# Scores of a head pair: two half-row matmuls, or two full-row matmuls against queries padded with zeros

### Which function is being tuned?

```python
q = rope((x @ Wq).reshape(B, S, 32, 64).transpose(0, 2, 1, 3))
k = rope((x @ Wk).reshape(B, S, 8, 64).transpose(0, 2, 1, 3))
v = (x @ Wv).reshape(B, S, 8, 64).transpose(0, 2, 1, 3)
k, v = repeat(k, 4, axis=1), repeat(v, 4, axis=1)
scores = einsum('bhqd,bhkd->bhqk', q, k) / sqrt(64.)
probs = softmax(where(causal, scores, -max))
x = layernorm(x + einsum('bhqk,bhkd->bhqd', probs, v) @ Wo)
gate, up = silu(qlinear(x, wq_gate, s_gate)), qlinear(x, wq_up, s_up)
x = layernorm(x + qlinear(gate * up, wq_down, s_down))
```

### What does the change do?

The queries of a pair are kept twice, in `qA` with rows 64 to 127 zero and in `qB` with rows 0 to 63 zero. Both score matmuls of a pair then read all 128 rows of `kT`. The zeros are written once, at the start. The last operation of the rotation, one add over 128 partitions, becomes two adds over 64. The buffers behind `qT` move by 4 KB.

```diff
-        qT = [at(f"qT{i}", L_ + 12 * KB + i * 2 * KB, NO, BF16) for i in range(2)]
...
+        qA = [at(f"qA{i}", L_ + 12 * KB + i * 2 * KB, NO, BF16) for i in range(2)]
+        qB = [at(f"qB{i}", L_ + 16 * KB + i * 2 * KB, NO, BF16) for i in range(2)]
...
-        def dve_rope_out(v, r, dst, sin, w):
+        def dve_rope_mid(v, r, sin, w):
             sh = Sh[r % 2][:].rearrange("p (s c) -> p s c", c=w)
             v.wait_ge(s_rope, 3 * r + 1)
             v.tensor_tensor(sh, sh, sin, ALU.mult).then_inc(s_rope, 1)
             v.wait_ge(s_rope, 3 * r + 3)
-            v.tensor_tensor(dst, T1[r % 2][:], Sh[r % 2][:], ALU.add).then_inc(s_rd, 1)
...
             if p >= 2:
                 v.wait_ge(s_s, NU * (p - 1))
-            dve_rope_out(v, 16 + 2 * p + b, qT[p % 2][:, b * 512:(b + 1) * 512], sin, 128)
+            r, cs = 16 + 2 * p + b, slice(b * 512, (b + 1) * 512)
+            dve_rope_mid(v, r, sin, 128)
+            v.tensor_tensor(qA[p % 2][0:64, cs], T1[r % 2][0:64, :], Sh[r % 2][0:64, :], ALU.add).then_inc(s_qa, 1)
+            v.tensor_tensor(qB[p % 2][64:128, cs], T1[r % 2][64:128, :], Sh[r % 2][64:128, :],
+                            ALU.add).then_inc(s_rd, 1)
...
+            for i in range(2):
+                v.memset(qA[i][64:128, :], 0.0).then_inc(s_zero, 1)
+                v.memset(qB[i][0:64, :], 0.0).then_inc(s_zero, 1)
...
             if u == 0 or u == 6:
+                t.wait_ge(s_zero, 4)
+                t.wait_ge(s_qa, 2 * p + b + 1)
                 t.wait_ge(s_rd, 16 + 2 * p + b + 1)
             for i, kc in enumerate(kcs):
                 for e in range(2):
                     mm = t.matmul(Ps[n % 2][:, e * 512 + i * w: e * 512 + (i + 1) * w],
-                                  kT[64 * e:64 * e + 64, gp * S + kc * 128: gp * S + (kc + 1) * 128],
-                                  qT[p % 2][64 * e:64 * e + 64, b * 512 + lo * 128:(b + 1) * 512],
+                                  kT[:, gp * S + kc * 128: gp * S + (kc + 1) * 128],
+                                  (qA, qB)[e][p % 2][:, b * 512 + lo * 128:(b + 1) * 512],
                                   start=True, stop=True)
```

More of the change, by code:

```diff
@@ L136, in build_program @@
         Wq = [at(f"Wq{i}", L_ + i * 4 * KB, 2048, BF16) for i in range(3)]
-        qT = [at(f"qT{i}", L_ + 12 * KB + i * 2 * KB, NO, BF16) for i in range(2)]
[L138 to L141, removed]
+        qA = [at(f"qA{i}", L_ + 12 * KB + i * 2 * KB, NO, BF16) for i in range(2)]
+        qB = [at(f"qB{i}", L_ + 16 * KB + i * 2 * KB, NO, BF16) for i in range(2)]
+        Sh = [at(f"Sh{i}", L_ + 20 * KB + i * 2 * KB, 512, F32) for i in range(2)]
+        T1 = [at(f"T1{i}", L_ + 24 * KB + i * 2 * KB, 512, F32) for i in range(2)]
+        Tr = at("Tr", L_ + 28 * KB, 512, F32)
+        RB = at("RB", L_ + 30 * KB, 512, F32)
         Xb = at("Xb", L_, ND * NO, BF16)
@@ L170, in build_program @@
             sem(n) for n in ("one", "k", "v", "q", "vcp", "rope", "rd"))
+        s_qa, s_zero = sem("qa"), sem("zero")
         s_s, s_e, s_m, s_pv, s_nt, s_norm = (sem(n) for n in ("s", "e", "m", "pv", "nt", "norm"))
@@ L289, in dve_kv @@
                 dve_rope_in(v, r, Bk[j][:], cos, 512)
-                dve_rope_out(v, r, kT[:, j * S + nb * 512: j * S + (nb + 1) * 512], sin, 512)
+                dve_rope_mid(v, r, sin, 512)
+                v.tensor_tensor(kT[:, j * S + nb * 512: j * S + (nb + 1) * 512], T1[r % 2][:], Sh[r % 2][:],
+                                ALU.add).then_inc(s_rd, 1)
             for b in range(2):
```

### Where does the old version spend its time?

One profiled execution on the slowest core, in us unless ns is written; L12 is line 12 of the kernel. 1 busy time (PEld: TensorE's weight loads), 2 busy tenths in 40 slices (PEclk: granted clock), 3 DMA queues, 4 the chain that ended last, 5 costly groups with the idle time before them and its releaser, 6 DMA issues.

```text
span 1599.5 us, 20866 instructions; the slowest of 8 cores (1596.9 to 1599.5 us)
## 1 busy us (share of the span) xinstructions
PE 1519.2 (95%) x7424; PEld 649.6 (41%) x7424; DVE 730.7 (46%) x1261; ACT 398.3 (25%) x460; POOL 101.5 (6%) x182
## 2 busy tenths in 40 slices
PE   4999999999999899899999999999999999999995
PEld 2443333333333344444444444444444444444442
DVE  0354666676666534452235422245222255222387
ACT  0103777777777301511100011000010100101100
POOL 4000000000000000021100011100111000110000
PEclk9999999999999999999999999999999999999998
DMA  9940110101102992067740477720677701777122
GB/s 179 161 71 14 27 27 14 27 14 27 27 1 73 243 159 53 14 107 113 111 66 1 66 112 111 112 35 1 98 111 112 115 1 17 111 112 116 27 106 106
DMA packets 37906, 119.97 MB, mean 75 GB/s; under 512 B 3504, under 2 KB 11824, under 8 KB 35888
## 3 DMA queue, kind: packets, MB, share of 16 engines
q0 software_dynamic: 31776, 98.68, 39.0%
q1 hardware_dynamic: 6032, 19.97, 3.5%
HBM read 208.91 MB, written 8.39 MB: 136 GB/s over the span
## 4 chain that ended last, share of the span: by engine, by line
PE 82%; DVE 7%; issue 5%; ACT 3%; DMA 2%; POOL 0%; DVEq 0%; ACTq 0%; POOLq 0%
PE Bk L537 38%; PE Bk L571 14%; PE Pq L198 7%; PE Bk L451 6%; PE Po L322 5%; PE Ps L305 4%; ACT ExpT L360 3%; PE Bk L182 3%; PE Bk L189 3%; DMA Xf<-x 2%; DVE X L636 1%; DVE Tmp L633 1%; DVE ExpT L378 1%; DVE Stat L486 1%; DVE Sh L258 1%
## 5 line engine op out<-in xcount | busy, mean ns | idle before, releaser
L360 ACT ACTIVATE ExpT<-Ps 128x1024 bf16<-128x1024 f32 (+1 forms) x320 | 296.4, 939 | 100.9 <-PE Ps L305 100.1
L537 PE MATMUL Bk<-Xb,Wu 128*128 128x512 bf16 x1408 | 318.2, 379 | 0.0
L537 PE MATMUL Bk<-Xb,Wg 128*128 128x512 bf16 x1408 | 318.2, 379 | 0.0
L571 PE MATMUL Bk<-Wd,At 128*128 128x512 bf16 x1408 | 304.9, 379 | 1.3 <-DVE Tmp L633 1.3
L604 DVE SCALAR_TENSOR_TENSOR At<-Bk,Su,Gs 128x512 bf16<-128x512 f32 x88 | 66.1, 751 | 443.9 <-PE Bk L537 440.9
L581 ACT ACTIVATE Gs<-Bk,Sg 128x512 bf16<-128x512 f32 x88 | 60.6, 688 | 763.2 <-PE Bk L537 763.2
L571 PEld LDWEIGHTS Bk<-Wd,At 128*128 128x128 bf16 x1408 | 137.6, 98 | 167.9 <-issue 2.2
L537 PEld LDWEIGHTS Bk<-Xb,Wu 128*128 128x128 bf16 x1408 | 137.8, 98 | 165.8
L537 PEld LDWEIGHTS Bk<-Xb,Wg 128*128 128x128 bf16 x1408 | 137.7, 98 | 165.6
L322 PE MATMUL Po<-ExpT,Vst 128*128 128x512 bf16 (+3 forms) x768 | 164.4, 330 | 25.1 <-DVE AoT L395 14.5
L633 DVE TENSOR_TENSOR Tmp<-Bk,SdB 128x512 f32<-128x512 f32 x128 | 88.1, 689 | 89.4 <-PE Bk L571 89.3
(11 more groups left out here) (63 smaller groups left out, 734.4 us busy)
## 6 DMA issues: line engine op xcount, KB each, us to landing
Wg<-wg POOLq DMA_DIRECT2D x44, 512.0 KB, 8.5
Wu<-wu POOLq DMA_DIRECT2D x44, 512.0 KB, 11.2
Wd<-wd POOLq DMA_DIRECT2D x44, 512.0 KB, 5.6
Xf<-x POOLq DMA_DIRECT2D x16, 512.0 KB, 52.7
Wq<-wq POOLq DMA_DIRECT2D x16, 512.0 KB, 5.1
X<-xt SPq DMA_DIRECT2D x4, 2048.0 KB, 30.6
Wo<-wo POOLq DMA_DIRECT2D x4, 2048.0 KB, 25.0
out<-X SPq DMA_DIRECT2D x8, 1024.0 KB, 4.0
```

Source lines behind the costliest of these rows:

```text
L360: a.activation(ExpT[:, (n % R) * 1024:(n % R + 1) * 1024].rearrange("p (e c) -> p e c", c=512)[:, :, 0:w2], Ps[n % 2][:].rearrange("p (e c ...
L537: mm = t.matmul(out[:], w[:, dc * 128:(dc + 1) * 128], Xb[:, dc * NO + th * 512: dc * NO + (th + 1) * 512], start=(dc == 0), stop=(dc == 15))
L571: mm = t.matmul(Bk[4 + k % 4][:], At[s][:, tt * 128:(tt + 1) * 128], Wd[s][:, fq * 512:(fq + 1) * 512], start=(s == 0), stop=(s == GRP - 1))
```

### How fast was the old version?

| | |
|---|---|
| time, median of 3 runs | 1601.4 us (lowest 1601.22) |
| profiled execution, its own time | 1601.18 us |
| its span (slowest core; all cores) | 1599.5 us (1596.9 to 1599.5) |
| attention stage | about 144.8 to 545 us |
| 320 to 420 us: TensorE busy | 93.09 us |
| 320 to 420 us: VectorE busy | 66.53 us |
| 320 to 420 us: ScalarE busy | 74.86 us |
| granted TensorE clock, 145 to 520 us | 1.00 |
| 170 to 520 us: value matmul waits for `AoT` (L395) | 10.4 us in 14 waits |
| 170 to 520 us: value matmul waits for the mask (L378) | 8.9 us in 14 waits |
| 170 to 520 us: score matmul waits for the exponential (L360) | 5.3 us in 15 waits |

### What happened to the run time?

Change in run time: +1.2%.

The changed kernel takes 1622.1 us (median of 20 runs) against 1601.6 us for the kernel before (median of 20). The ratio is 1.012, with a 95% interval of 1.0103 to 1.0138: slower by 1.2%. Medians of a kernel's time are over all its executions, while the ratios compare only those in which no die shows a lower granted clock; in these the changed kernel took 1620.3 to 1622.2 us (median 1621.6), just above the top of the forecast range, 1621 us.

A forecast was written before the change was run, and what follows sets the result against it. TensorE, VectorE and ScalarE were taken to set the pace in turn over a pair of heads. +0.69 + 0.20 - 0.12 = +0.77 us per pair, over 15 pairs +11.5 us, gave 1612.5 us; range 1604 to 1621 us.

The forecast's parts named there:

- The rival that adds over 64 partitions take half the time: Split adds take half the time in SBUF only, and narrow units' gains reach the end: not slower, about 1600 us.
- The first term: VectorE's chain from normalization to unit 5's mask: the split add puts in 0.69 us per pair.
- The second term: Start of a pair, where ScalarE sets the pace: second scores come 0.20 us later, delaying exponential, mask and normalization.
- The third term: Units 6 to 15, TensorE's pace: full rows cost 0.21 us more but save both gaps; -0.12 us per pair.
- the narrow units: Units not 512 wide: gain 0.06 to 0.11 us each, but only lengthen TensorE's waits for ScalarE or VectorE.
- The strongest way to over 2% slower: The 0.11 us gaps belong to semaphore waits and stay: adds 34 us, about 1647 us; slower by over 2% had 0.07.

### Why was the prediction right about the cause and too low in the size?

The main cause of the loss is the second add that the zero-padded copies need. It stands in VectorE's order ahead of a mask that TensorE waits for, in every pair of heads, and makes that mask 0.83 us later. With the split add alone, and the scores as before, the kernel took 1616.0 us against 1601.9 us (ratio 1.0086 of the whole 1.012). With the changed kernel's mask moved ahead of the adds, and nothing else changed, it took 1602.5 us.

The forecast was +11 us, by 0.77 us in each of 15 pairs; measured were 20 us, and 1.29 us in each of the 14 pairs that can be compared. The second add makes 0.83 us of these, full rows 0.29 us and two added semaphore waits of TensorE 0.17 us.

- **The place was right.** The forecast said that the stretch from the first to the sixth value unit of a pair is VectorE's chain and that the split add lengthens it in full. It did: as a mean over 14 pairs 3.93 us became 4.76 us, and TensorE's wait for the mask went from 0.64 us to 1.31 us. The rival that adds over 64 partitions take half the time fell: they take 0.68 and 0.69 us.
- **The first term was mis-sized: 0.69 us, measured 0.83 us.** I took the duration of one more operation. What counts is the distance to the next start. One add over 128 partitions holds the next operation back 0.61 us, because that starts before the add ends (303.00 + 0.69 us against a mask at 303.61 us). The two halves take 0.72 us each, start to start: 1.44 - 0.61 = 0.83 us. The 0.73 us behind an operation on rows 64 to 127 stood in the trace before (299.40 us, and the next at 300.13 us). With the add made twice over 128 partitions the same chain grew by only 0.60 us. The Trainium skill, "VectorE: DVE Perf Modes", section "Two Vector instructions with no wait between them", says that an instruction whose inputs or output start in another group of 32 partitions than those of the last such access starts only when all earlier ones have finished. The trace agrees: starts of 0.71 to 0.73 us where the start row changes, 0.59 to 0.61 us where it does not. No run separates the changed start row from the count of 64 partitions.
- **The second term was nearly right: 0.20 us, measured 0.16 us.** At the first scores of a pair, TensorE has been waiting, and the second score matmul, now behind the first, makes the exponential start 0.75 us after the first matmul instead of 0.55 us.
- **The third term had the wrong sign: -0.12 us, measured +0.30 us.** It stood for all the rest of the pair. Units 6 to 15 were read rightly: full rows in those ten units alone left the time at 1602.0 us against 1601.9 us, and the pair at 24.88 us. So two half-row matmuls in parallel with a gap of about 0.1 us on either side are worth as much as two full-row ones at 512 columns. The Trainium skill, "TensorEngine Tiling (Array Packing)", section "Key Properties", says that changing the tiling mode drains TensorE; the trace agrees, since the gaps vanish when all matmuls are full-row, though the scores wait on the same semaphores. What the forecast left out is the stretch from unit 16 to the next pair's unit 0, which grew from 3.48 to 3.85 us, for two reasons. First, it held that the narrow units lie where TensorE waits anyway; but there ScalarE waits for the scores too, and full rows deliver them later: exponential 16 starts 0.64 us after its first matmul instead of 0.49 us, and exponential 18 0.75 us instead of 0.55 us. With full rows alone the stretch grew by 0.19 us. Second, it put the semaphore waits that the change adds at nothing. TensorE now takes four of them in a row behind the exponential that it waited for, where it took two, 0.106 us apart, and resumes 0.46 us after it instead of 0.29 us. The split add alone, with one more wait, brought 0.09 us.
- **The strongest way to over 2% slower did not come.** It had the gaps belong to the semaphore waits. With full rows alone the kernel took 1605.9 us, a ratio of 1.0026 and not 1.02.
- **The sum.** 14 pairs at 0.77 us would have been 10.8 us, and they cost 18.1 us. The other 2.3 us of the 20.4 us lie in the first and the last pair, which the forecast did not look at; the last alone differs by 1.4 us from core to core of one execution of the kernel before. Two slips in the sum are small: ten units at 0.01 us are 0.10 and not 0.12 us, and 11.5 us on 1601.4 us give 1612.9 and not 1612.5 us.

One thing stays open: in 3 of 14 pairs of the kernel before, the second of the two semaphore waits starts 0.26 us and not 0.106 us after the first, and no row says why.

### What carries over to other kernels?

Before adding an operation to an engine that is only half busy, look at what stands behind it in that engine's order and who waits for that: one more operation of 0.7 us in each of 15 pairs, on an engine busy two thirds of the stage, cost most of 14 us; with the mask ahead of it, the wait for the mask was gone. Price an added operation by the distance from its start to the next start in the trace, for the same rows, and not by its duration. Where two engines take turns in setting the pace, a matmul pair that is no dearer in throughput can still be later in its result, and that is paid wherever the next engine is waiting. Count the semaphore waits too: one that was long fulfilled still cost about 0.1 us where TensorE resumed after a wait, and putting them ahead of the one that ends last would be worth a try (no run here did).

### What did the runs show of the hardware that was not expected?

- Half-row pairs start together and cost 0.32 us for 512 columns, including the way in; the way back costs about 0.1 us more. Replaced by full-row pairs the period of six matmuls is the same to 0.01 us (1.30 against 1.29 us).
- Semaphore waits in a row on TensorE's sequencer start 0.106 us apart even when they are fulfilled: from the end of the exponential to the scores behind it, 0.25 us with two waits, 0.36 us with three, 0.46 us with four.
- The last pair of heads, which has no query matmuls, shows a lower granted clock: on the slowest core 0.92 as a mean over its 40.6 us in the kernel before, and 0.50 between 523 and 528 us; TensorE had waited 2.84 us for the normalization, up to 524.21 us. With the split add alone, the mean was 0.84 and the stretch 43.1 us, though that stretch has no split add on its chain; with full rows alone it was 0.96 and 40.6 us:

```profile
515.90:559.00 43.10, 34.93 (x174) 11.11 (x174) 20.51 (x42) 28.16 (x31) 1.06 (x2) 0.84 0.82 216
```

```profile
508.10:548.70 40.60, 33.51 (x174) 15.29 (x174) 19.83 (x41) 28.86 (x32) 1.06 (x2) 0.96 0.80 206
```

This is not shown to be the work of the change. The same stretch differs as much between the cores of one execution: 40.6 to 42.1 us in the kernel before, and 40.8 us (clock 0.92) to 44.0 us (0.84) with the split add alone. So 1 to 3 us of a comparison of slowest cores can come from this tail.
